# Threshold search moved ahead of the last full superblock's second feed-forward matmuls, bias additions spread over the head, three key mask slots

## What was changed

- **Search ahead.** The superblocks 5 and 6 share their bundles now: gates, W1 to W3 of superblock 6 stand between the F1 products of superblock 5, and the router weights of the last block come before the second matmuls of superblock 5. The search's eight `pick` steps then alternate with the halves of these (and with F1 of superblock 6). Superblock 6 gets its own places for n2T (`aggT`) and the hidden values (`G`). Two of the additions to Y move into the loop that updates X.
- **Bias additions.** `bias_all` is split into three calls, after superblocks 2, 3 and 4, each of up to four blocks by one instruction.
- **Constants.** DVE makes `ident` first, as soon as POOL's first two constants are there, and PE waits for it alone. The other constants come after the second layer norm.
- **Three key mask slots** instead of two; some small buffers share room with others for that. `AHEAD` has 11 other numbers, in the stretch of blocks 4 to 19.

```diff
+    KR = 3
-    AHEAD = (1, 1, 2, 2, 2, 2, 2, 5, 9, 14, 16, 21, 25, 29, 34, 35, 40, 45, 48, ...
+    AHEAD = (1, 1, 2, 2, 2, 2, 2, 5, 10, 13, 18, 24, 26, 29, 33, 39, 40, 47, 48, ...
...
-        oh_key = sb("oh_key", [P, 2 * 4 * GC], F16)
+        oh_key = sb("oh_key", [P, KR * 4 * GC], F16)
...
-                fixed.append([("n2T", s)] + [("F1", (s, c)) for c in range(HC // 2)])
...
-            tail = [("F1", (NS - 1, c)) for c in range(HC // 2, HC)] + downs(NS - 1, *range(blocks(NS - 1)))
+            y, z = NS - 2, NS - 1
+            fixed.append([("n2T", y)])
+            fixed.append([("aggT", z)] + hidden(y, 0, 1) + [("gates", z)] + hidden(y, 1, 3))
+            fixed.append([("W1", z)] + hidden(y, 3, 4) + [("W2", z)] + hidden(y, 4, 5) + [("W3", z)] + hidden(y, 5, HC))
+            fixed.append([("n2T", z)])
+            tail = [[x] for x in downs(y, 0, 1, 2, 3)]
+            fixed.append(tail.pop(0))
+            tail += [hidden(z, 0, HC // 2), hidden(z, HC // 2, HC)]
             for r in range(ROUNDS):
-                n = 2 if r < 2 else 1
-                fixed.append([("pick", r)] + tail[:n])
-                tail = tail[n:]
-            fixed.append([("ties", 0)] + tail)
+                fixed.append([("pick", r)] + tail.pop(0))
+            fixed.append([("ties", 0)] + [x for bundle in tail for x in bundle] + downs(z, *range(blocks(z))))
...
+        BIASES = {2: (0, 1), 3: (2, 3), 4: (4, 5, 6)}
...
-            dve.wait_ge(consts, N_CONSTS - 1)
...
+            dve.wait_ge(consts, 2)
+            nc.vector.tensor_scalar(ident[:, :], iota[:, :], pcol[:, :], None, ALU.is_equal).then_inc(ident_ready, 1)
...
-            def bias_all():
-                dve.wait_ge(weights_in, 16 * N_LOADS)
-                for t in range(NB):
-                    nc.vector.tensor_tensor(X[:, t, :], X[:, t, :], b3[:, :], ALU.add)
-                nc.vector.tensor_tensor(bg[:, :], bi[:, :], bh[:, :], ALU.add).then_inc(bias_ready, 1)
+            def biases(*supers):
+                if supers[0] == 0:
+                    dve.wait_ge(weights_in, 16 * N_LOADS)
+                    nc.vector.tensor_tensor(bg[:, :], bi[:, :], bh[:, :], ALU.add).then_inc(bias_ready, 1)
+                for s in supers:
+                    t, n = 4 * s, blocks(s)
+                    nc.vector.tensor_tensor(X[:, t:t + n, :], X[:, t:t + n, :],
+                                            b3[:, :].unsqueeze(1).broadcast_to([P, n, D]), ALU.add)
...
             ln(1)
+            constants()
             edge_lists()
...
+                if t == 4 * (NS - 2) + 1:
+                    add(NS - 2, 1)
+                if t == NB - 2:
+                    add(NS - 1, 0)
```

More of the change, by code:

```diff
@@ L55, in build @@
     ROUNDS = 32 // BITS
[L56 to L57 removed]
+    AHEAD = (1, 1, 2, 2, 2, 2, 2, 5, 10, 13, 18, 24, 26, 29, 33, 39, 40, 47, 48, 51, 54, 56, 56, 57, 57,
+             58, 58, 59, 60, 62, 62, 62, 63, 64, 64, 66, 66, 66, 67, 68, 68, 70, 70, 70, 71, 72, 72, 72, 74, 74)
     SHARE = 5
@@ L100, in build, with n2T, hidden_of @@
         assert HC * D == 2048 and KC * 512 == 1024 and TW <= 1024
+        def n2T(s):
+            return aggT if s == NS - 1 else fT
+        def hidden_of(s):
+            return G[:, 0:2, :].rearrange("p g n -> p (g n)").rearrange("p (c n) -> p c n", c=HC) if s == NS - 1 else hT
         def counts(b):
@@ L350, in vector_order @@
                     t, j, h = s
-                    if h == 1 and t < NS - 1 and j % 2 == 1:
+                    if h == 1 and t < NS - 2 and j % 2 == 1:
                         vector_steps.append(("add0" if j < 2 else "add1", t))
@@ L705, in _ @@
                         b = big("n2T", s, c)
-                        nc.scalar.activation(fT[:, c, 0:n], b[:, 0:n], ACT.Copy).then_inc(big_free, 1)
+                        nc.scalar.activation(n2T(s)[:, c, 0:n], b[:, 0:n], ACT.Copy).then_inc(big_free, 1)
                 elif kind == "F1":
@@ L710, in _ @@
                     b = big("F1", t, c)
-                    nc.scalar.activation(hT[:, c, 0:n], b[:, 0:n], ACT.Gelu_apprx_tanh,
+                    nc.scalar.activation(hidden_of(t)[:, c, 0:n], b[:, 0:n], ACT.Gelu_apprx_tanh,
                                          bias=fb1[:, c:c + 1]).then_inc(big_free, 1)
@@ L850, in down @@
                 for c in range(h * HC // 2, (h + 1) * HC // 2):
-                    last = nc.tensor.matmul(bank, hT[:, c, j * P:(j + 1) * P], F2[:, c, :],
+                    last = nc.tensor.matmul(bank, hidden_of(s)[:, c, j * P:(j + 1) * P], F2[:, c, :],
                                             start=(c == 0), stop=(c == HC - 1))
@@ L1010, in sm, with constants @@
                 return SM[n % 2]
-            dve.wait_ge(consts, N_CONSTS - 1)
[L1014 to L1022, removed]
+            dve.wait_ge(consts, 2)
+            nc.vector.tensor_scalar(ident[:, :], iota[:, :], pcol[:, :], None, ALU.is_equal).then_inc(ident_ready, 1)
+            def constants():
+                dve.wait_ge(consts, N_CONSTS)
+                nc.vector.tensor_scalar(earlier[:, :], iota[:, :], pcol[:, :], None, ALU.is_gt)
+                nc.vector.tensor_copy(digits_f[:, :], digits[:, :])
+                for r in range(ROUNDS):
+                    last = nc.vector.tensor_scalar(shifted[:, r, :], digits[:, :], 32 - BITS - BITS * r, None, ALU.logical_shift_left)
+                step(last)
+                step(nc.vector.tensor_tensor(cand[:, :], shifted[:, 0, :], flip[:, :], ALU.bitwise_xor))
+                nc.vector.memset(cand[:, 0:1], 0)
+                nc.vector.tensor_scalar(pad_low[:, :], pcol[:, :], float(LAST), -3e38, ALU.is_ge, ALU.mult)
             def ln(s):
@@ L1274, in make_keys_of @@
                 c = dve.snap(key_col, min_val=0, max_val=4 * QP)
-                slot = dve.snap((v % 2) * (4 * GC), min_val=0, max_val=4 * GC)
+                slot = dve.snap((v % KR) * (4 * GC), min_val=0, max_val=(KR - 1) * 4 * GC)
                 ones_of = oh_key[:, ds(slot, 4 * GC)].rearrange("p (t n) -> p t n", t=4)
@@ L1393 @@
 N_EDGE_LOADS = 9
-N_CONSTS = 32
+N_CONSTS = 31
 def kernel(**inputs):
```

59 lines of the change are left out of this document (35 added, 24 removed).

## The program it belongs to

```
f   = layernorm(x)
msg = relu(relu(f @ W_r.T + b_r) @ W_r.T + b_r)      r = relation of the edge, f of its source
agg = sum of msg over the edges of each destination node
i, f, g, o = split(agg @ W_ih.T + b_ih + b_hh)        c = sigmoid(i)*tanh(g); hn = sigmoid(o)*tanh(c)
x   = x + relu(relu(hn @ W1.T + b1) @ W2.T + b2) @ W3.T + b3
n   = layernorm(x);  w = n @ wr + br
the (k-1) nodes with the largest w get  y = (gelu(n @ w1 + b1) @ w2 + b2) * w, the others 0
out = x + n + y                                       k = 3125 // 2
```

## The kernel as it stood

| | |
|---|---|
| median of 3 runs (lowest to highest) | 929.6 us (928.75 to 931.38) |
| the profiled execution: its own time, its span | 926.0 us, 924.2 us |
| PE busy; mean granted clock | 731.7 us (79% of the span); 0.925 of full |
| POOL, DVE, ACT busy | 530.0 (57%), 428.1 (46%), 194.3 us (21%) |
| gathers (L587) | 512, 498.3 us busy |
| chain that ended last, by engine | PE 41%, POOL 27%, issue 17%, DVE 8% |

### One profiled run, no edit

The page is one execution under the profiler, slowest core; times in us unless marked ns, Lnnn a source line. Parts: engine busy times, 40 slices in busy tenths (PEclk is TensorE's granted clock), DMA queues, the critical chain, the costliest instruction groups (busy, mean ns, idle before and its releaser), DMA issues.

```text
span 924.2 us, 12905 instructions
## 1 busy us (share of the span) xinstructions
PE 731.7 (79%) x2779; PEld 402.9 (44%) x2779; DVE 428.1 (46%) x1272; ACT 194.3 (21%) x332; POOL 530.0 (57%) x598
## 2 busy tenths in 40 slices
PE   1989994676676977597968988989698898798950
PEld 1555552233332443243533553554363564464740
DVE  4646358777674777275042233151133224214066
ACT  1344330000000111010231313313122222232320
POOL 9000003777777777777777777777777777700000
PEclk9999997799997999799998999998798999898985
DMA  8111122333333333335433333333333333300004
GB/s 245 46 46 46 46 69 76 105 102 100 103 104 103 107 103 103 103 106 181 149 97 103 102 106 100 100 106 103 105 100 105 105 100 103 99 8 0 1 1 139
DMA packets 44537, 86.07 MB, mean 93 GB/s; under 512 B 10162, under 2 KB 27587, under 8 KB 44486
## 3 DMA queue, kind: packets, MB, share of 16 engines
q0 software_dynamic: 24576, 67.14, 24.9%
q1 hardware_dynamic: 17648, 14.89, 5.1%
q10 hardware_dynamic: 2262, 3.42, 1.1%
HBM read 75.66 MB, written 9.75 MB: 92 GB/s over the span
## 4 chain that ended last, share of the span: by engine, by line
PE 41%; POOL 27%; issue 17%; DVE 8%; DMA 4%; DVEq 2%; ACT 1%; POOLq 1%; SPq 0%; PEldq 0%
POOL ring L587 25%; PE BIG L800 12%; PE SM L851 7%; PE BIG L759 5%; PE AG L906 5%; DMA ring<-message_table,rows 4%; PE AG L769 3%; PE SM L769 3%; PE BIG L740 2%; PE BIG L944 2%; PE SM L975 1%; DVE oh_key L1281 1%; DVE X L1387 1%; DVE X L1131 1%; PE SM L829 1%
## 5 line engine op out<-in xcount | busy, mean ns | idle before, releaser
L587 POOL DMA_INDIRECT ring<-message_table,rows x512 | 498.3, 973 | 170.2 <-issue 161.1
L906 PE MATMUL AG<-ring,onehot 128*128 x608 | 164.4, 406 | 69.4 <-SPq L468 52.4
L1281 DVE TENSOR_SCALAR oh_key<-iota,lists 128x400 f16 x464 | 129.8, 341 | 57.0 <-PE BIG L944 46.9
L944 PE MATMUL BIG<-oh_key,oh_row 128*128 x464 | 111.5, 362 | 45.2 <-DVE oh_key L1281 32.4
L906 PEld LDWEIGHTS AG<-ring,onehot 128*128 x608 | 69.6, 115 | 154.0 <-issue 125.7
L1311 DVE TENSOR_TENSOR onehot<-dst,iota_b 128x512 f16 x152 | 64.0, 425 | 113.9 <-PE AG L906 91.5
L800 PE MATMUL BIG<-fT,half_a 128*128 128x512 f32 (+1 forms) x224 | 100.6, 610 | 4.7 <-ACT fT L706 4.7
L944 PEld LDWEIGHTS BIG<-oh_key,oh_row 128*128 x464 | 53.5, 116 | 98.8 <-issue 90.4
L851 PE MATMUL SM<-half_b,late 128*128 128x256 f32 x400 | 91.8, 382 | 0.6 <-ACT late L711 0.6
L851 PEld LDWEIGHTS SM<-half_b,late 128*128 128x128 f32 x400 | 76.0, 192 | 17.3 <-issue 7.3
L800 PEld LDWEIGHTS BIG<-fT,half_a 128*128 128x128 f32 x224 | 45.3, 218 | 55.5 <-issue 48.4
(11 more groups left out here) (206 smaller groups left out, 648.7 us busy)
## 6 DMA issues: line engine op xcount, KB each, us to landing
ring<-message_table,rows POOLq DMA_INDIRECT x512, 2.8
message_table<-late SPq DMA_DIRECT2D x12, 512.0 KB, 2.9
X<-in_x SPq DMA_DIRECT2D x6, 512.0 KB, 6.4
out<-X SPq DMA_DIRECT2D x24, 128.0 KB
half_a<-in_f ACTq DMA_DIRECT2D x1, 1024.0 KB, 8.9
half_b<-in_f ACTq DMA_DIRECT2D x1, 1024.0 KB, 6.2
half_a<-in_w_ih_t ACTq DMA_DIRECT2D x1, 768.0 KB, 5.7
WR<-in_w_rel_t ACTq DMA_DIRECT2D x1, 512.0 KB
```

Of the source, the lines that this page charges most:

```text
L587: nc.gpsimd.indirect_dma_start(ring[:, to * W:(to + 1) * W], None, table, bass.IndirectOffsetOnAxis(ap=rows4[:, k:k + 1], axis=0)).then_in ...
L906: mm = nc.tensor.matmul(AG[b % 2][:, :], tile_of(hots, j), rows[:, 2 * j * W:2 * (j + 1) * W].bitcast(F16), start=not more and j == 0, sto ...
L944: mm = nc.tensor.matmul(b[:, 0:GC], tile_of(rows, j), keys[:, 2 * j * GC:2 * (j + 1) * GC].bitcast(F16), start=not more and j == 0, stop=F ...
L1281: last = nc.vector.tensor_scalar(ones_of[:, j, :], iota16[:, :], key4[:, j:j + 1], float(-g * GC), ALU.subtract, ALU.is_equal)
```

## Timing with the edit

Change in run time: -2.6%.

The changed kernel took 903.8 us (median of 4 runs, 901.05 to 909.92) against 929.2 us (926.3 to 931.38): a ratio of 0.9735, interval 0.9711 to 0.9759. The forecast was 901.7. The profiled execution was the longest of the four, 909.92 us with a span of 908.1, so the traces differ by 924.2 - 908.1 = 16.1 us, while the medians differ by 25.4.

The account below looks back on a forecast made before the run. POOL's own pace, 1.285 us per gather, was taken to bound the gather stage, with other limits at the two ends; gains of 6.8 + 4.8 + 16.3 = 27.9 us took 929.6 to 901.7 us, range 897 to 910.

Parts of the forecast that it names:

- Constants later: Head: DVE's layer norm starts earlier, gaining 6.8 us until POOL's message bias limits it; bounds 0 and 6.9.
- Bias additions: End of the head: last `lows` no longer wait behind additions to X; gain 4.8 us, their cost elsewhere put at nothing.
- The first gather "at about 139": End of the head: both head gains together start the first gather 11.6 us earlier, at about 139 us.
- Search ahead: Tail: first count 16.6 us earlier, rounds still 2.30 us with half-blocks inside; first update of X 16.3 us earlier.
- 1.5 us added for waits on ACT: Tail, before the first count: PE's waits for ACT's table loads and gelu; 0 to 6 us as bounds.
- Rival A: Search: second matmuls run at the lower clock, seven rounds cost 13 us more, 915 us (half slow 908); chance 0.10.
- Key slots and the numbers of AHEAD: Gather stage: third key mask slot and new order numbers change nothing, as POOL showed no stall before.
- Rival C: Gather stage: four more count groups ahead of block 7's second piece fill the ring; 905 us; chance 0.07.
- the last sign of the prediction: Gather stage: the whole is wrong if POOL waits on PE beyond its ordinary gap or the pitch grows from 1.285 us.
- Rival D: Gather stage: more DVE key masks slow POOL's gathers; 0.055 us each cancels the gain, at worst 976 us; chance 0.03.
- Rival B: Head: its earlier start is lost to DVE's moved constants or POOL, leaving 4.8 + 16.3, 908.5 us; chance 0.10.
- 3.6 us carried over: Whole kernel: the old runs' median, 929.6 us, stood 3.6 above the profiled 926.0; the same difference was assumed afterwards.

## Looking back

### Why the prediction held, and where it failed

*Constants later: right.* The step said that the gain stops at POOL's preparation of the bias, 6.8 us. The row above names POOL as the releaser, at 25.70; the first gather came 6.25 us earlier. The difference to 6.8 is POOL's: it was done at 24.43 + 1.21 = 25.64, not at 25.11. The medians give 9.0, more than the trace; what the rest is stays open.

*Bias additions: right.* 4.8 us were expected; the medians give 4.5 and POOL's gap 4.9. The cost of the additions elsewhere, put at nothing because of the PSUM banks, is nothing: PE's pace in that stretch is unchanged (a copy each 1.27 us).

*The first gather "at about 139": 2 us off in the profile shown.* It was 141.40, 139.42 and 140.93 in three profiles of the changed kernel, 139.42 to 141.54 in all those with the same head. The sum is at the early end of that; PE's lower clock at one place of the head makes much of the scatter (below).

*Search ahead: right, in place and size.* The first count came 16.7 us earlier (16.6 predicted), the round is 2.30 us with the half-blocks inside it, the clock there 1.00, and the end took 17.0 us again. Of the 1.5 us added for waits on ACT, PE spent 0.67 and 0.56. With the end alone the first count came 874.88 - 813.25 = 61.6 us behind the last gather, 16.1 less than before, so this gain doesn't hang on the head. Rival A is gone with that.

The Trainium skill, "ScalarE: Activation LUTs", section "What ACT_TABLE_LOAD costs", adds a drain of 1.38 us to a load of 1.28. In the new order PE waits 0.67 us for the gates' function behind one of the loads, so this trace can say more. ACT's timeline ahead of the search:

```profile
850.65 1.28 ACT L708 ACT_TABLE_LOAD   x1
851.94 1.98 ACT L708 ACTIVATE late<-BIG,bg 128x128 f32<-128x128 f32 x6
853.82 0.41 ACT L711 ACTIVATE late<-late 128x256 f32<-128x256 f32 x1
854.25 1.28 ACT L731 ACT_TABLE_LOAD   x1
855.54 0.69 ACT L731 ACTIVATE late<-BIG,fb 128x512 f32<-128x512 f32 x1
```

The next function starts 0.01 us behind each of these loads, and each load 0.01 to 0.02 us behind the function ahead of it: 1.28 us a switch and no drain, here as in the earlier trace rows.

*"Key slots and the numbers of AHEAD. Both lie in the gather stage: nothing, by rows 1." This step failed*, in its second half. It put the new order at nothing on the strength of the waits in the old one. Rows 1 show no stall there, and I took that for slack; they say nothing of how near the ring was to full in another order. The new numbers cost 4 to 6 us of the median and 6.1 us of gaps in the profile. Rival C named the event, "The ring runs full", and its price, a few us, but not the place: it looked at the four count groups ahead of block 7's second piece, while it was the bundle with the second half of F1 that places 21 and 22 now let pass. The count groups were counted; this bundle was not. Its cover, eight slots or 41 us, was too large as well: 22 gathers, some 28 us, were free when PE left the ring. By the last sign of the prediction, a wait of POOL on PE above its ordinary gap (3.7 us) and a longer pitch (1.305), its account of the gathers' stage is wrong for the new order; the accounts of the two ends stand.

*Rival D is wrong:* beside a DVE busy for 40.78 of 50 us POOL's share stayed 38.39 of 50. The rule of the Trainium skill that was named with it ("SBUF — State Buffer", section "Who interferes with whom": DVE's two-port modes and GpSimd lock each other out for a whole instruction) doesn't show in this trace either. No row tells whether these DVE instructions ran in such a mode. *Rival B is wrong:* the head's gain reached the gathers.

*Why the sum still came close.* In the profiles the sum holds without the new numbers: with the old ones the profiled executions took 899.2 and 898.2 us, 26.9 and 27.8 less than 926.0, and 27.9 was forecast. What did not hold is the 3.6 us carried over from the profiled execution of before to its median: the runs of this kernel lie at 898.6 too, not at 901.7, so by the medians the parts are worth 32 us. Why the old kernel's runs lay above its profile and these don't is open. The new AHEAD takes 4 to 6 us back. The forecast, 901.7, lies between the kernel without that loss (898.6) and the one with it (902.9 to 904.0). That it came so near is partly luck: two deviations had opposite signs. The range's lower end is not what its terms give either: 1.5 us of waits, 0.1 of the head and 1 of spread below 901.7 are 899, not 897.

### What to carry to other kernels

A producer that never waits now says nothing of the slack: when the order of its consumer changes, add up all that the consumer does between two visits, in us, and hold it against what the slots last that are free when it leaves, which need not be all of them (here 22 gathers of 32). Leave room in that sum for a stretch at the lower clock, and test a table of order numbers apart from the change that it came with. And the profiled execution need not be the median one: here it had 6 us more than the median, and the loss in the trace was larger than in the runs.

### What the runs showed of the hardware

- *PE's clock behind one wait.* After waits of 4.63 to 4.79 us for a gather the same 24 gate matmuls took 13.10, 12.86 and 12.53 us in the three profiles of the changed kernel, and 10.57 us in the two with places 21 and 22 set back, although PE's order up to there is the same. After waits of up to 3.6 us (nine profiles) they always took 10.57. The clock was down behind the long wait in all five: the four ring products there took 1.71 to 1.90 us, at full clock 1.05. In two profiles it was back before the gates, in three only within them. What decides that stays open.
- *The same head starts its gathers at 139.42 to 141.54 us.* The traces show most of it as clock: the 28 matmuls of the lists took 4.85 to 4.99 us in the seven profiles that start at 140.93 or later, as in the changed kernel's first one (below, second row), and 3.36 us in the three that start at 139.42, as in the kernel before (first row).

```profile
63.13 3.36 PE L789 MATMUL BIG<-ring,ones 128*128 128x128 f32 x28 [2.41 <-ACT lists L650]
...
57.21 4.99 PE L809 MATMUL BIG<-ring,ones 128*128 128x128 f32 x28 [2.40 <-ACT lists L670]
```

- *Single gathers of 1.3 to 2.0 us*, against mostly 0.95 for the others, 8 to 15 in a profile, in all kernels. They make most of the scatter of the gathers' pitch, up to 0.01 us (1.2956 in the profile of the end alone, with no wait of POOL above 0.3 us: its 15 are together 10.6 us longer than 0.95 each, the 9 of before 6.0). Their cause wasn't tried.
